# Score-maximum rows issued from GpSimd's queue instead of SyncE's, with the static order of all engines planned again

**Profile.** One profiled execution on the slowest core, in us unless ns is written; L12 is line 12 of the kernel. 1 busy time (PEld: TensorE's weight loads), 2 busy tenths in 40 slices (PEclk: granted clock), 3 DMA queues, 4 the chain that ended last, 5 costly groups with the idle time before them and its releaser, 6 DMA issues.

```text
span 1166.8 us, 24380 instructions
## 1 busy us (share of the span) xinstructions
PE 1019.2 (87%) x9564; PEld 791.3 (68%) x9564; DVE 703.7 (60%) x1956; ACT 670.5 (57%) x1446; POOL 332.3 (28%) x558
## 2 busy tenths in 40 slices
PE   3477878988999999999998869899999988998988
PEld 2234645757767766878886747675986875887877
DVE  4438283784894983876755853684855654556332
ACT  2062636547656648475675468448575565685753
POOL 4012231333521612352431222233233331231221
PEclk7566997999999989999999889899999999999999
DMA  7421414417155542065255513522543435435231
GB/s 255 142 85 47 155 51 122 140 53 212 49 141 161 143 98 64 29 151 141 74 117 145 158 42 80 186 76 65 124 136 80 93 92 131 114 88 127 71 95 60
DMA packets 47315, 128.14 MB, mean 110 GB/s; under 512 B 12640, under 2 KB 17760, under 8 KB 46944
## 3 DMA queue, kind: packets, MB, share of 16 engines
q1 hardware_dynamic: 35680, 88.82, 28.8%
q0 software_dynamic: 11520, 37.76, 10.7%
HBM read 60.47 MB, written 14.68 MB: 64 GB/s over the span
## 4 chain that ended last, share of the span: by engine, by line
PE 46%; DVE 19%; SPq 11%; ACT 10%; DMA 9%; issue 3%; POOL 2%; ACTq 0%; POOLq 0%; DVEq 0%
DVE t_negmax L1559 8%; PE bank L1202 8%; PE bank L1215 7%; SPq L745 5%; ACT t_probs L1384 5%; PE bank L1266 3%; PE bank L1089 3%; DMA t_pair<-in_pieces 3%; SPq L721 3%; PE bank L1052 3%; DMA t_slot1k<-t_stage_hi 3%; DVE t_negmax L1558 3%; PE bank L1115 3%; PE bank L1138 2%; PE bank L1293 2%
## 5 line engine op out<-in xcount | busy, mean ns | idle before, releaser
L1384 ACT ACTIVATE t_probs<-bank 128x512 f32<-128x512 f32 (+1 forms) x512 | 253.9, 590 | 95.5 <-PE bank L1089 48.5
L1559 DVE TENSOR_REDUCE t_negmax<-bank 128x2 f32<-128x512 f32 x384 | 240.1, 683 | 47.3 <-PE bank L1052 37.5
L1202 PE MATMUL bank<-t_page,t_pair 128*128 128x256 f32 x576 | 177.7, 410 | 14.1 <-DMA t_pair<-in_pieces 9.0
L1434 ACT ACTIVATE t_page<-bank,t_resident 128x256 f32<-128x256 f32 x288 | 128.5, 486 | 102.9 <-PE bank L1208 90.8
L1662 DVE TENSOR_TENSOR t_page<-bank,t_page 128x256 f32<-128x256 f32 x248 | 96.8, 419 | 114.4 <-ACT t_page L1434 110.4
L1215 PE MATMUL bank<-t_pair,t_page 128*128 128x128 f32 x1152 | 149.1, 276 | 0.0
L1215 PEld LDWEIGHTS bank<-t_pair,t_page 128*128 128x128 f32 x1152 | 139.3, 191 | 5.0 <-issue 2.5
L927 POOL DMA_DIRECT2D t_pair<-in_pieces x144 | 79.9, 557 | 194.5 <-PE bank L1215 194.5
L1208 PE MATMUL bank<-t_CS,t_pick 128*128 128x256 f32 x248 | 121.4, 489 | 0.0
L1202 PEld LDWEIGHTS bank<-t_page,t_pair 128*128 128x128 f32 x576 | 95.4, 201 | 34.9 <-DMA t_pair<-in_pieces 13.5
L823 POOL TENSOR_TENSOR t_rstd<-t_ve,t_minus_half 128x2 f32<-128x2 f32 x80 | 56.3, 708 | 167.4 <-DVE t_ve L1501 108.4
(11 more groups left out here) (148 smaller groups left out, 1691.9 us busy)
## 6 DMA issues: line engine op xcount, KB each, us to landing
t_pair<-in_pieces POOLq DMA_DIRECT2D x144, 256.0 KB, 3.4
t_slot1q<-t_stage_hi SPq DMA_DIRECT2D x128, 128.0 KB, 2.4
t_slot1k<-t_stage_hi SPq DMA_DIRECT2D x128, 128.0 KB, 2.4
hold<-t_stage_hi SPq DMA_DIRECT2D x32, 256.0 KB
t_slot0q<-hold SPq DMA_DIRECT2D x16, 512.0 KB, 4.6
t_slot0k<-hold SPq DMA_DIRECT2D x16, 512.0 KB, 5.5
t_slot1q<-t_stage_lo SPq DMA_DIRECT2D x64, 128.0 KB, 2.4
t_slot1k<-t_stage_lo SPq DMA_DIRECT2D x64, 128.0 KB, 2.5
```

The lines of the kernel that those rows point to most:

```text
L1202: ins = pe.matmul(dst[:, 0:S], expert(b, m, e)[:, 0:C], page(b, "xT", (1, 6)[m])[:, :], start=True, stop=True)
L1384: return act.activation(probs[inst("probs", b, a, h // 4)][:, h % 4, 0:n], bank(b, "sb", a, h)[:, 0:n], ACT.Exp, scale=scale)
L1434: return act.activation(page(b, "G", m, e)[:, :], bank(b, "eu", m, e)[:, 0:S], f, bias=col(bias, e, 1))
L1559: return dve.tensor_reduce(to[:, 0:T, x], src[:, :].rearrange("p (t n) -> p t n", t=T), AX.X, ALU.max, negate=True)
```

**Starting point.**

- time, median of 3: 1159.31 us
- profiled execution, its time / its span: 1168.52 / 1166.8 us
- mean granted TensorE clock: 0.931
- TensorE busy: 1019.2 us, 87%
- VectorE busy: 703.7 us, 60%
- ScalarE busy: 670.5 us, 57%
- GpSimd busy: 332.3 us, 28%
- hardware queue (SyncE's issues), share of 16 engines: 28.8%
- software queue (GpSimd's issues), share of 16 engines: 10.7%

**Reference program.**

```python
# first block: x + (causal self-attention + cross-attention) @ Wp, T = 256, H = 16, D = 8
att = jnp.einsum('bhqd,bhkd->bhqk', q, k) * scale
att = jnp.where(causal[None, None], att, -jnp.inf)
y = jnp.einsum('bhqk,bhkd->bhqd', jax.nn.softmax(att, axis=-1), v)
attc = jnp.einsum('bhqd,bhkd->bhqk', qc, kc) * scale
y = y + jnp.einsum('bhqk,bhkd->bhqd', jax.nn.softmax(attc, axis=-1), vc)
...
# third block, twice (self with a mask after the softmax, then cross), H = 16, D = 32
a = jax.nn.softmax(jnp.einsum('bhsd,bhtd->bhst', q, k) * D ** (-0.5), axis=-1)
o = jnp.einsum('bhst,bhtd->bhsd', a, v)
```

**Modification.** The step `rows` is played by GpSimd instead of SyncE. The planner is told 570 ns for each issue instead of 650, and a delay after it of 1300 ns in the first block and 200 ns in the others, where it had none. The starts of elements 2 to 7 and the priority shifts of several steps are changed, so the order on all engines is planned again. The copies, their sizes and their semaphores are the same.

```diff
-OFFSETS = [0, 16239, 32478, 48717, 64957, 81196, 96435, 112675]
-BIAS = {"r3": -1000, "vc": 7000, "rstd": -1000, "half": -8000, "pk": -8000, "gout": 1000}
+OFFSETS = [0, 16239, 34478, 50717, 66957, 83196, 98435, 114675]
+BIAS = {"r3": -2000, "vc": 5000, "rstd": -4000, "half": -12000, "pk": -8000, "gout": 1000, "hi": 6000, "ge": -1000,
+        "tx": 1000, "stack1": 1000, "back0": -8000, "lns": -1000, "eg": 1000}
...
-        add("SP", "rows", (a, g), issue * 650, [("ml", (a, g))], give=[("page", ("mhl", a, g))])
+        add("POOL", "rows", (a, g), issue * 570, [("ml", (a, g))], give=[("page", ("mhl", a, g))], late=1300 if a < 2 else 200)
...
-            play("SP", dict(load=load, out0=out0, back0=back0, stack1=stack1, rows=rows, store=store))
+            play("SP", dict(load=load, out0=out0, back0=back0, stack1=stack1, store=store))
...
+            def rows(b, a, g):
+                for s, v in still(pool, "ml", b, a, g):
+                    pool.wait_ge(s, v)
+                m = page(b, "mhl", a, g)
+                if a < 2:
+                    k = inst("slot0", b, a)
+                    for x in (0, 1):
+                        dst = slot0[0][k][24 + x:P:32, 2 * g:2 * g + 2, :]
+                        pool.dma_start(dst.bitcast(F32), m[32 * x:32 * x + 8, :]).then_inc(s_rows0[g][k], 16)
+                    return
+                for half in (0, 1):
+                    k = inst("slot1", b, a - 2, 2 * g + half)
+                    for x in (0, 1):
+                        dst = slot1[0][k][KROWS + x:KROWS + x + 1, :, :]
+                        src = m[32 * x + 4 * half:32 * x + 4 * half + 4, :]
+                        pool.dma_start(dst.bitcast(F32), src).then_inc(s_rows1[k], 16)
```

More of the change, by code:

```diff
@@ L745, in stack1 @@
                     sp.dma_start(dst.bitcast(F32), part[HR * j:HR * (j + 1), :, :].bitcast(F32)).then_inc(s_stack1[k], 16)
[L747 to L762, removed]
             def store(b):
@@ L927, in pair @@
                 pool.dma_start(pairs[k][:, :, :], pieces[m][:, 2 * g:2 * g + 2, :]).then_inc(s_paired[k], 16)
-            play("POOL", dict(rstd=rstd_, xpre=xpre, yadd=yadd, aff=aff, xop=xop, xsp=xsp, xsa=xsa, xb=xb, causal=causal, mask=mask, br=br, pair=pair))
+            play("POOL", dict(rstd=rstd_, xpre=xpre, yadd=yadd, aff=aff, xop=xop, xsp=xsp, xsa=xsa, xb=xb, causal=causal, mask=mask, br=br, rows=rows, pair=pair))
         @block.tensor
```

**Forecast.** TensorE was taken to set the time where the change acts, with the gain bounded by its waits: 1159.3 - 16 (half of 32.8 us of stands) + 6 (given back) = 1149 us, range 1134 to 1167.

**Outcome.** New time over old: 1.0132, so slower.

The changed kernel takes 1175.09 us against 1159.79 us of the kernel before: the ratio is 1.0132, with a 95% interval of 1.0089 to 1.0174. It is slower; I had forecast 1149 us. An execution can fall into a slower state of the chip: ratios and their intervals leave such ones out (here one of 1179.02 us, of the kernel before beside the first three runs), while times are medians of all, so the two differ a little.

A forecast was written before the change was run, and what follows sets the result against it.

The forecast's parts named there:

- The step that the relief of SyncE would shorten TensorE's stands: TensorE's waits for rows and stacked operands, 32.8 us: 106.7 us of issues leave SyncE, half removed, 16 us gained.
- The step that failed: GpSimd's queue: 6 us lost to slower arrival of rows and to row and weight steps sharing one queue.
- That GpSimd would stay below 40% of the span: GpSimd's busy time: 192 issues add 103 us to 332.3 us, still below 40% of the span.
- The way that I gave for the other side: Half of 64 row steps behind GpSimd's weight-buffer stands or masks, a third reaching TensorE: 27 us, 1170 us; slower, chance 0.24.
- The step that the new order adds or loses nothing: New order of all engines: could add or lose some us, which no row shows; put at zero.

The follow-up runs named there:

- the first three runs: On one chip: kernel before with only rows moved to GpSimd, 1179.09 us; changed kernel with rows back on SyncE, 1188.11 us; changed kernel again, 1175.65 us.

**Why the prediction was wrong.**

**The main cause.** Neither part of the change makes the kernel faster. Issuing the rows from GpSimd costs 20.6 us when nothing else is changed (1179.09 us against 1158.49 us, with the order of the other engines kept). The order made anew costs 29.6 us when the rows stay on SyncE (1188.11 us), and together with the move it does not bring the 20.6 us back: the whole change took 1175.65 us on the same chip. What costs in the move is the issue time in GpSimd's in-order queue, placed right behind a wait for the maxima. With SyncE sending all rows as before, and GpSimd merely waiting at those places and then issuing 192 copies of the same sizes to a spare tensor, the kernel took 1189.86 us against 1163.88 us, a ratio of 1.0235. Waiting alone was free (ratio 1.0011), issuing without waiting cost 0.9%.

**How it reaches TensorE.** GpSimd also computes the power step of every normalisation and the sum of two attention outputs, which TensorE turns next. A row step of the later attentions is four issues, about 2 us. With the queue move alone, two such groups, 2.06 and 2.02 us, ran shortly before one of these sums, and TensorE stood 3.55 us for it; before, it did not stand there at all. VectorE's stand for the power step grew from 21.0 to 30.9 us, and with the stand-in copies to 31.9 us. The Trainium skill, in "TensorE: Matmul & The Clock Gate", section "Architectural detail: the array is 16× 32×32, not 1× 128×128", calls GpSimd's queue "per-Q7 strict FIFO", first in, first out on each of its cores, the Q7; the trace agrees, with the sum starting at 306.85 us, when the issues ahead of it ended.

Stands are about half of the cost. Against the trace with waits alone, which is near the median of the kernel before, that of the queue move alone is 21.5 us longer: TensorE is idle 11.1 us longer, and 10.4 us come from the same products taking longer at a lower granted clock (0.924 against 0.932). Some 2 us after the stand of 3.55 us ended, the clock was at its lower level, 1.2 GHz, for over 6 us, though TensorE was busy again, where the kernel before stayed at 2.4 GHz.

**What of this is left in the changed kernel: little.** TensorE stands only 0.9 us for the sum there (6.6 us with the queue move alone), and VectorE 25.2 us for the power step, against 24.4 us with the same new order and the rows on SyncE. The new order shortens these stands and brings others: TensorE waits 16.8 us for weights instead of 9.0, and 33.8 us for maxima instead of 24.7. In all TensorE is no more idle than before, 149.3 and 145.0 us in two traces against 147.6 and 145.7 us; in the second, 8.7 us longer than the first trace of before, it is busy 11.3 us longer, at a clock of 0.922 against 0.931. Why the changed kernel runs at the lower clock more of the time is not shown.

**The step that the relief of SyncE would shorten TensorE's stands: right for the stands, not for the time.** I had counted 32.8 us of stands for rows and stacked operands and taken half as removed. In the trace of the changed kernel they are 10.9 us, so 21.9 us went. With the queue move alone, at the old order, 21.0 us were left, so 11.8 us went. That such stands are worth 16 us of time is not shown: the only estimate, below, is 5 us.

**The step that failed: 6 us to be given back, for a slower way of the rows and for row and weight steps in one queue.** The issues on GpSimd, with their waits, cost 26.0 us by themselves (1189.86 us against 1163.88 us, with no row sent by GpSimd), and neither of the two reasons is the one that counts: the rows came in time (below), and TensorE's stands for weights went from 9.0 to 10.2 us only, with the queue move alone. I looked at what the rows would stand behind, and not at what would stand behind the rows: the power steps and the sums. That GpSimd would stay below 40% of the span was right, 37%, and says nothing. In the changed kernel every wait shortened came back elsewhere: all of TensorE's waits were 142.5 us before and 140.6 us after, with those for weights at 16.8 us instead of 9.0 and those for VectorE at 69.5 us instead of 54.2.

**The way that I gave for the other side: near in time by chance, wrong in mechanism.** It had the rows delayed behind GpSimd's stands for weight buffers or its masks, and 1170 us. Rows sent by GpSimd do not arrive too late: with the queue move alone TensorE stood 12.9 + 3.5 us for rows, against 13.8 + 7.1 us before, and when GpSimd sent one of the two parts of every row and SyncE the other, so that TensorE still needed GpSimd's, the kernel took 1166.81 us against 1163.88 us, a ratio of 1.002 that includes 1.

**The step that the new order adds or loses nothing: wrong.** With the new order and the rows back on SyncE the kernel took 1188.11 us, 29.6 us above before; moving the rows to GpSimd gains 12.5 us in that order (10 us by the ratios), while it loses 20.6 us in the old one. Each order suits its own queue better, and the parts do not add. Planning anew with the old constants took 1222.59 us against 1163.88 us, so the new starts and shifts repaired most of what the planning had spoilt. What makes the new order slower on SyncE's queue was not tried; the trace shows longer stands for weights (22.2 us against 9.0) and for maxima (32.9 us against 24.7).

**What stays open.** The stand-in copies cost 26.0 us and the real move 20.6 us, which would leave 5 us for the relief of SyncE; the intervals of their ratios, 1.0168 to 1.0301 and 1.0134 to 1.0238, overlap. The stand-in copies also move bytes of their own, and what these cost without the issues was not measured; the same copies without a wait cost 10.8 us in all.

**What to carry to other kernels.**

Before moving copies to an engine that also computes, look at the steps that will stand behind them in its queue and ask who waits for those; the busy share of the engine does not answer this. Here a wait in such a queue cost nothing and issues without a wait 0.9%, while a wait followed by up to 2 us of issues cost 2.35%: leave part of the issues on the other queue (moving half of them cost 0.2%, not told from zero) or keep all on the queue that computes nothing. Only half of the cost showed as idle time of TensorE, so compare its busy time and its granted clock as well. The Trainium skill, in "Trainium Kernel Development and Optimization", section "Key Constraints", says that issuing copies from several engines only saves issue time, since all run on the same DMA engines; here the traffic was the same on both sides (128.14 and 128.15 MB), and the issue time saved on SyncE was paid for on GpSimd.

**What the runs showed of the hardware.**

The issue of a row copy takes GpSimd about as long as SyncE: in the changed kernel (ns minimum/median/maximum)

```profile
L916 POOL DMA_DIRECT2D t_slot0q<-t_page x64: 569/582/783, 51.9 to 792.7; - x64
```

```profile
L923 POOL DMA_DIRECT2D t_slot1q<-t_page x128: 497/508/606, 221.2 to 1080.8; - x128
```

against 521 and 573 ns on SyncE. From issue to landing these take 1.9 and 1.6 us in the median; the trace before gives no such time for SyncE's. More than expected was the spread between executions of one program: the changed kernel took 1168.8 us at a granted clock of 0.937 and 1183.0 us at 0.922, so that a single pair of traces, 1167.1 against 1166.8 us, hid a difference of 15 us in the medians.
